# Decoder layer: twelve unread products on TensorE ahead of the first score of the second attention

## The diff under test

In each of the steps 30 to 35, behind the maxima of that step, TensorE makes two products of a 64x128 float16 piece of the identity with a 64x512 piece of the weights into the whole of `bank_o`. Nothing reads them; the first `pv` begins its sums afresh. Ahead of them TensorE waits until `bank_o` has been zeroed.

```diff
--- before.py
+++ after.py
@@ -1093,6 +1093,7 @@
         SPLIT_SELF, SPLIT_CROSS = SELF + 3, CROSS + 3
         FILL = 7
         BIASED = (FILL + 7, FILL + 14, FILL + 21)
+        HELD = range(ROWS_AT - 2, SCORE)
         FAR = P // 2
         MOVES = 8
         ROW_M = 3 * D2
@@ -1342,6 +1343,12 @@
                         pe.matmul(to[:, n * PART:n * PART + keys], q[u % 3][o:o + ROW_M, pair, x, qb * P:(qb + 1) * P],
                                   k[u % 3][o:o + ROW_M, pair, x, 0:keys], start=True, stop=True).then_inc(sm["pe_b"], 1)
 
+            def hold(times):
+
+                pe.wait_ge(sm["cleared"], 1)
+                for _ in range(times):
+                    pe.matmul(bank_o[:, :], ident16[0:FAR, :], whi[0:FAR, 0:S], start=True, stop=True)
+
             def rows(u):
                 use = score_use["rows", u]
                 pe.wait_ge(sm["dve_n"], u + 1)
@@ -1473,6 +1480,8 @@
                 u, i = unit_at(n, MAX, SLOT)
                 if u is not None:
                     maximum(u, i)
+                if n in HELD:
+                    hold(2)
                 u, i = unit_at(n, SCORE, SLOT)
                 if u is not None:
                     score(u, i)
```

## The program it belongs to

```python
# B=4, T=512, C=256, H=16, D=16
q, k, v = heads(x @ Wq + bq), heads(x @ Wk + bk), heads(x @ Wv + bv)
att = einsum('bhqd,bhkd->bhqk', q, k) * scale
att = where(causal, att, -inf)
y = einsum('bhqk,bhkd->bhqd', softmax(att), v)
qc, kc, vc = ...              # the same, keys and values from the second input
y = y + einsum('bhqk,bhkd->bhqd', softmax(einsum('bhqd,bhkd->bhqk', qc, kc) * scale), vc)
x = layernorm(x + (y @ Wp + bp))
```

## Where the time went without the edit

| | |
|---|---|
| time, median of 3 runs | 1214.04 us (1213.51 to 1215.16) |
| the profiled execution's own time | 1216.16 us |
| span of its trace | 1214.4 us |
| mean granted TensorE clock | 0.977 |
| PE busy | 1136.7 us (94%) |
| DVE busy | 904.5 us (74%) |
| ACT busy | 806.9 us (66%) |
| granted clock, 592 to 599 us, by single us | 1.00 in each |
| granted clock, 599 to 600 us | 0.87 |
| granted clock, 600 to 613 us, by single us | 0.50 in each |
| granted clock, 614 to 680 us | 1.00 throughout |

### Its profile

One profiled execution on the slowest core, in us unless ns is written; L12 is line 12 of the kernel. 1 busy time (PEld: TensorE's weight loads), 2 busy tenths in 40 slices (PEclk: granted clock), 3 DMA queues, 4 the chain that ended last, 5 costly groups with the idle time before them and its releaser, 6 DMA issues.

```text
span 1214.4 us, 24625 instructions
## 1 busy us (share of the span) xinstructions
PE 1136.7 (94%) x8357; PEld 514.3 (42%) x8357; DVE 904.5 (74%) x2855; ACT 806.9 (66%) x1518; POOL 562.9 (46%) x566
## 2 busy tenths in 40 slices
PE   6699999999999999978999999999888999999998
PEld 2334444344444444424422223222223466666666
DVE  3577777777778877885888888998994767666564
ACT  4566666666666666664477887877786876756563
POOL 0987777788888888865232323524211040000000
PEclk9899999999999999998889999999998999999999
DMA  6644333343333233203221212122103412424200
GB/s 207 178 114 127 91 101 82 82 117 84 83 84 83 83 84 83 67 1 84 70 56 53 80 54 77 56 60 64 45 28 113 165 71 70 156 71 156 70 19 18
DMA packets 81570, 102.86 MB, mean 85 GB/s; under 512 B 11842, under 2 KB 73026, under 8 KB 81446
## 3 DMA queue, kind: packets, MB, share of 16 engines
q1 hardware_dynamic: 81030, 100.77, 28.7%
q10 hardware_dynamic: 416, 0.53, 0.2%
HBM read 65.27 MB, written 10.68 MB: 63 GB/s over the span
## 4 chain that ended last, share of the span: by engine, by line
PE 54%; DVE 18%; issue 16%; ACT 10%; ACTq 1%; DMA 1%; POOL 1%; SPq 0%; DVEq 0%; POOLq 0%
PE a_s L1467 10%; PE a_m L1453 7%; PE a_o L1386 6%; PE a_o L505 5%; DVE a_s L853 4%; PE a_m L1342 4%; DVE a_mx L1802 3%; PE a_s L1366 3%; ACT a_nat L677 3%; PE a_a L169 3%; PE a_s L1453 2%; ACT a_pt L1607 2%; DVE x_acc L876 2%; PE a_s L495 2%; PE a_e L554 1%
## 5 line engine op out<-in xcount | busy, mean ns | idle before, releaser
L1607 ACT ACTIVATE a_pt<-a_s 128x512 f32<-128x512 f32 (+1 forms) x448 | 228.3, 571 | 76.4 <-PE a_s L1366 66.7
L705 ACT ACTIVATE a_pt<-a_s 128x512 f32<-128x512 f32 x256 | 152.7, 598 | 156.2 <-DVE a_s L853 152.7
L1802 DVE TENSOR_REDUCE a_mx<-a_m 128x1 f32<-128x512 f32 x256 | 163.1, 684 | 24.9 <-PE a_m L1342 24.7
L844 DVE CUSTOM_DVE_ANT_0 a_junk<-a_m,a_rtile 128x512 f16<-128x512 f32 x256 | 167.2, 686 | 5.7 <-issue 5.7
L951 POOL TENSOR_TENSOR a_ps<-a_ps,a_pt 128x512 f32<-128x512 f32 x126 | 157.1, 1267 | 1.6 <-ACT a_pt L705 1.6
L2036 POOL TENSOR_SCALAR_AFFINE_SELECT a_pt<-a_pt 128x512 f32<-128x512 f32 x64 | 40.6, 634 | 205.9 <-ACT a_pt L1607 205.8
L853 DVE TENSOR_TENSOR a_s<-a_s,a_near 128x218 f32<-128x218 f32 (+1 forms) x256 | 107.8, 432 | 32.9 <-PE a_s L496 32.8
L505 PE MATMUL a_o<-a_pt,a_v 128*64 128x512 f32 x512 | 125.4, 611 | 0.0
L1799 DVE CUSTOM_DVE_ANT_0 a_junk<-a_m,a_causal 128x512 f16<-128x512 f32 (+3 forms) x256 | 113.7, 486 | 9.0 <-issue 8.9
L963 POOL TENSOR_TENSOR x_acc<-x_acc,a_part 128x256 f32<-128x256 f32 x120 | 87.7, 731 | 45.6 <-DVE x_acc L876 45.6
L833 DVE TENSOR_TENSOR a_nat<-a_a,a_nat 128x512 f16<-128x512 f32 x64 | 44.3, 692 | 82.3 <-ACT a_nat L677 82.3
(11 more groups left out here) (314 smaller groups left out, 2598.0 us busy)
## 6 DMA issues: line engine op xcount, KB each, us to landing
a_rtile<-lines SPq DMA_DIRECT2D x32, 448.0 KB, 3.9
a_q<-a_nat SPq DMA_DIRECT2D x192, 64.0 KB
a_k<-a_nat SPq DMA_DIRECT2D x192, 64.0 KB
a_vy<-in_Wa SPq DMA_DIRECT2D x12, 1024.0 KB, 5.0
a_vy<-in_Wb SPq DMA_DIRECT2D x12, 1024.0 KB, 7.5
a_qk<-halves SPq DMA_DIRECT2D x40, 128.0 KB, 2.8
halves<-a_held SPq DMA_DIRECT2D x16, 256.0 KB, 2.2
halves<-a_held SPq DMA_DIRECT2D x32, 128.0 KB, 2.4
```

Of the source, the lines that this page charges most:

```text
L705: act.activation(pt[:, n % RING, ::-1], bank_s[j % 2][:, :], ACT.Exp, scale=SC1 / QS).then_inc(sm["act_s"], 1)
L844: dve.tensor_tensor_reduce(junk[h][:, :], bank_m[h][:, :], rtile[:, u % 3, h, qb * P:qb * P + S], -1 / MAXROW, 3e38, ALU.add, ALU.min, mx[ ...
L1607: act.activation(to, frm, ACT.Exp, scale=SC2 / QS).then_inc(sm["act_s"], 1)
L1802: dve.tensor_reduce(mx[u % 2][:, qb, to:to + 1], frm, AX.X, ALU.max).then_inc(sm["dve_b"], 1)
```

## Expected

The prediction took TensorE at half clock as the chain at the second attention's start: 2.4 us to win, 0.4 us delay, a little back, 2.2 us net, so 1214.0 - 2.2 = 1211.8 us, between 1209.3 and 1216.3 us.

## On the chip

Run time stayed within half a per cent, down by 0.4%.

| | before | after |
|---|---|---|
| median of 17 executions each | 1213.99 us (1212.13 to 1217.19) | 1209.62 us (1204.30 to 1213.05) |
| ratio | | 0.996, 95% interval 0.995 to 0.997 |
| the profiled execution's own time | 1216.16 us | 1204.30 us |
| span of its trace | 1214.4 us | 1202.6 us |
| mean granted clock in that trace | 0.977 | 0.991 |

The kernel became faster by 4.4 us. The two traces are 11.8 us apart, since the trace after is of the quickest of its 17 executions; most of that difference lies outside the place of the change, and has to be taken apart first.

The account below looks back on a forecast made before the run.

Parts of the forecast that it names:

- TensorE at half clock is the chain there, and that filling its idle time keeps the clock: Start of the second attention: three products take 1.40 us at half clock, 0.75 us at full; filled, no fall at 600 us.
- the first unit's time from first score to first score, 22.7 us, would become the second unit's 20.3 us, 2.4 us to win: Gain term, second attention: with the clock kept, the first unit's 22.69 us would match the second's 20.31 us, winning 2.4 us.
- the added products delay the first score by 0.4 us: Cost term: added products spilling over the idle time delay row product, row sending and first score by about 0.4 us.
- "a little": Unsized gain term: the last steps ahead of the first score are shortened a little too.
- the forecast's 0.25 us: Assumed cost of one added product at full clock, about 0.25 us; 0.47 us at half clock.
- 2.2 us predicted: Net gain forecast at the start of the second attention, 2.2 us, carried to the end by the later units.
- the idle 1.13 us from 596 to 600 us is the hole that costs the clock: Ahead of the row product: TensorE idle 1.13 us; with that hole filled, the fall at 600 us should not come.
- the clock might fall later all the same, just ahead of the first score, and the last six products run at half clock, 2.8 us, to 1216.6 us: Strongest opposing case: VectorE and row transfer still leave TensorE waiting; 2.8 us on the chain, 1216.6 us; slower given 0.19.

## Afterwards

### Why the prediction had the mechanism right and the size wrong

The main cause of the outcome: the twelve products keep TensorE at full clock over the first scores of the second attention, where the traced execution of the kernel before runs at half clock for 13.6 us. The change measured 4.4 us faster (1213.99 to 1209.62 us, ratio 0.996, 0.995 to 0.997). With the same twelve products cut to 2 columns, so that their instructions, weight loads and wait remain and only their time is gone, the kernel took 1214.12 us, ratio 1.0002, and in its trace the clock fell at the first scores. In two executions of one kernel with six of the twelve products, the one that kept the clock did the same work, from step 30 (where the added products begin) to the copy of the second unit's rows, 3.23 us faster than the one that lost it. The median mean clock rose from 0.980 to 0.986; 2 x (1 - clock) x span makes some 48 us of half clock before and 34 us after, one such fall less.

The Trainium skill, page "TensorE: Matmul & The Clock Gate", part on the HAM clock gate, says that the throttled state is the default and that activity releases it. The trace agrees, with 1.00 instead of 0.50 at the first scores once unread products fill the idle time.

Point by point:

- **That TensorE at half clock is the chain there, and that filling its idle time keeps the clock: right.** The trace before has three projection products at 1.40 us in the chain, the trace after 0.75 us, and the chain is VectorE's until 603 us.
- **That the first unit's time from first score to first score, 22.7 us, would become the second unit's 20.3 us, 2.4 us to win: this is the step that failed.** The term was mis-sized. The full-clock time of the first unit was borrowed from the second, but it is 19.30 us, so 22.69 - 19.30 = 3.39 us. The second unit is no measure of the first: in the trace after, eight groups of products with the values (0.98 us each in the chain at full width) and two turnings back lie between its first score and the next unit's, six and one between the first unit's, which has no unit ahead of it. That this difference makes up the 1.01 us is argued from the counts and not tested.
- **That the added products delay the first score by 0.4 us, of which the shorter steps at full clock give "a little" back: both terms mis-sized, and their sum has the wrong sign.** The forecast needs 0.2 us for the "little" to come to 2.2 us, and names no source for it. With the products cut to 2 columns the first score came 8.23 us behind step 30, at full clock. The full products made it 8.83 us, a delay of 0.60 us; the kernel before, at half clock ahead of the score, took 9.09 us, so the clock gave 0.86 us back. (One added product at full clock took some 0.22 us, an estimate from groups of two and four of them at 0.59 and 1.02 us, against the forecast's 0.25 us.) The net is 0.26 us earlier instead of 0.2 us later. What held the first score before was the projection ahead of it at half clock, 1.40 us; after, it waits 0.29 us for the rows. Together 3.39 + 0.26 = 3.65 us, against 2.2 us predicted. The other 0.7 us of the median's 4.4 us are not placed; the interval of the ratio reaches down to 3.6 us. Falls elsewhere may hold part of it: one of 3.4 us at 681 us in the trace before, absent after, cost 0.71 us.
- **That the idle 1.13 us from 596 to 600 us is the hole that costs the clock: half right.** In the kernel before the fall does follow it. But with the 2-column products the same hole stayed open and the clock fell only 0.5 us behind the start of the first score. Filling the hole alone with six products left the kernel at 1213.94 us (ratio 0.9993), and in one of its two traces the clock fell at 602.4 us, just ahead of the first score, which waits for the rows. Six products behind the product that makes the rows gave 1212.25 us, all twelve there 1210.03 us (0.9966), with the hole open. Filling the stretch behind that product is enough; whether twelve ahead of it would do as well was not tried.
- **That the clock might fall later all the same, just ahead of the first score, and the last six products run at half clock, 2.8 us, to 1216.6 us: a real fall, an untested price.** The fall is what one trace of the kernel with the first six products alone shows, and what the mean clocks of 11 of its 12 executions point to; its median was 1213.94 us. But that kernel leaves out the last six, so the 2.8 us could not appear in it. With the last six alone, the five executions of low mean clock have a median of 1213.91 us, not 2.8 us above the kernel before (1214.07 us), but none of the five was traced. The sum itself was off: 1214.0 + 2.8 is 1216.8 us, and both figures lie outside the range that was to hold them, which ends at 1216.3 us.

What stays open: why one execution keeps the clock and another of the same kernel loses it, after the same 1.74 and 1.37 or 1.36 us of busy time in two stretches of 2 us. The Trainium skill, same page and part, says that the number of slow products at the start of a kernel differs between its executions, by where that start falls against a monitor that runs on its own. No run here shows whether that holds for a fall in the middle of a kernel.

### What to carry to other kernels

Where the trace shows the granted clock at 0.50 while TensorE is the chain, price the fall by the same stretch of work at full clock, not by a neighbour of another make-up, and look at what the half clock holds up ahead of it. Unread products in a free bank, at moments when TensorE waits for another engine or a transfer anyway, can keep the clock. How many it takes has to be tried: here six kept it in 1 or 7 of 12 executions, by place, twelve in all 12 or 17, as far as the mean clocks tell, and twenty-four added only their own time (0.78 us at the place; medians 1211.27 us against 1209.62 us). Judge such a change by many executions and their mean clocks; one trace of a kernel can show the clock kept where its median gained nothing.

### What the runs showed of the hardware

- The clock is not a function of the program alone: two executions of one kernel, with the same busy time of TensorE ahead of it (1.37 and 1.36 of 2 us), went on at 1.00 and at 0.50, 18.29 and 21.53 us between the row copies.
- The moment and the length of a fall vary with the same work: it came 5.0 us behind the products of step 30 and lasted 13.6 us in the kernel before, 8.0 us behind and 10.2 us long with six products ahead of the rows, 8.8 us behind and 10.2 us long with products of 2 columns.
- The price of half clock depends on the work in it: 10.2 us of it over the first scores cost 3.23 us between two executions of one kernel, 3.4 us in a later unit 0.71 us (before) and 0.66 us (twelve products behind the rows).
- Products of 64 rows by 512 columns that nothing reads served to keep the clock: twelve of them left it at 1.00 over the first scores, the same twelve with 2 columns did not.
